# Attention 1: TensorE's order within a key block, with one maximum product behind each pair of score or value products

### What is the reference?

```python
q = _lowrank(xh, Uq, Vq, bq)
k = _lowrank(xh, Uk, Vk, bk)
v = _lowrank(xh, Uv, Vv, bv)
scores = jnp.einsum('bqhd,bkhd->bhqk', q, k) / DH ** 0.5
attn = jax.nn.softmax(scores, axis=-1)
out = jnp.einsum('bhqk,bkhd->bqhd', attn, v)
```

### Which lines change?

Only the order of TensorE's instructions within a block changes. Before, a block ran score pair 0, maximum 0, score pair 1, maximum 1, value pair 0, value pair 1, maximum 2, maximum 3. After, it runs score pair 0, maximum 0, value pair 0, maximum 1, score pair 1, maximum 2, value pair 1, maximum 3. The products, their operands, their waits and the programs of the other engines stay the same. In the last two units, which have no maximum products, the order goes from score 0, score 1, value 0, value 1 to score 0, value 0, score 1, value 1.

```diff
                         score(0)
                         maximum(0)
-                        score(1)
-                        maximum(1)
                         if isinstance(j, int) and j + e == 0:
                             pe.wait_ge(MX.mnTc, u + 1)
                             if u >= 2:
...
                             att1_clear(pe, bank)
 
                         att1_pv(pe, n, e, bank, 0)
+                        maximum(1)
+                        score(1)
+                        maximum(2)
                         att1_pv(pe, n, e, bank, 1)
-                        maximum(2)
                         maximum(3)
```

### Where does the old version spend its time?

How to read it: one execution, slowest core, us unless ns; L and a number is a source line. 1 busy time by engine, 2 the same in 40 slices (tenths; PEclk the granted TensorE clock), 3 DMA queues, 4 the chain that set the end, 5 groups by cost and what they waited for, 6 DMA issues and landing times.

```text
span 1302.4 us, 21331 instructions
## 1 busy us (share of the span) xinstructions
PE 1037.4 (80%) x7662; PEld 513.8 (39%) x7662; DVE 697.6 (54%) x1435; ACT 811.6 (62%) x1115; POOL 166.0 (13%) x147
## 2 busy tenths in 40 slices
PE   4767888888887777698644088688899998999998
PEld 3643242221217677665433055577322222222211
DVE  5555533121112333367756238698788887888601
ACT  5567969999994555465535111244566666666797
POOL 1000005400000000053520006200481000000000
PEclk9888989999999887857857578899899999999999
DMA  6000001200005544410009902366210000000000
GB/s 182 1 1 1 2 1 35 70 1 1 1 1 178 161 142 134 137 56 17 18 9 136 138 10 64 124 200 190 59 37 1 1 1 1 1 1 1 2 17 17
DMA packets 69552, 69.94 MB, mean 54 GB/s; under 512 B 8880, under 2 KB 55888, under 8 KB 69456
## 3 DMA queue, kind: packets, MB, share of 16 engines
q1 hardware_dynamic: 65296, 60.25, 18.0%
q0 software_dynamic: 4096, 8.40, 2.1%
q10 hardware_dynamic: 64, 0.01, 0.0%
HBM read 52.50 MB, written 16.06 MB: 53 GB/s over the span
## 4 chain that ended last, share of the span: by engine, by line
PE 50%; ACT 18%; DVE 13%; issue 10%; DMA 5%; POOL 2%; SPq 2%; ACTq 0%; DVEq 0%; POOLq 0%
ACT sb_ring L1999 9%; PE ps L1324 8%; PE ps L1249 7%; PE ps L1307 7%; PE ps L684 5%; DMA sb_xs<-xs_dram 2%; POOL xs_dram L1965 2%; DVE sb_mxp L1258 2%; PE ps L1070 2%; DVE sb_mxp L1266 2%; PE ps L795 2%; PE ps L1079 2%; DVE sb_ring L671 1%; DMA parts_dram<-sb_pT 1%; PE ps L940 1%
## 5 line engine op out<-in xcount | busy, mean ns | idle before, releaser
L1316 ACT ACTIVATE sb_ring<-ps 128x1024 f32<-128x1024 f32 x256 | 249.1, 1021 | 106.3 <-PE ps L1307 105.4
L1999 ACT ACTIVATE sb_ring<-ps 128x1024 f32<-128x1024 f32 (+1 forms) x288 | 255.4, 1029 | 26.2 <-PE ps L684 15.9
L1258 DVE TENSOR_REDUCE sb_mxp<-ps 128x512 f32 (+1 forms) x384 | 241.3, 684 | 55.6 <-PE ps L1249 55.6
L1249 PE MATMUL ps<-sb_stack 96*128 96x512 bf16 x512 | 186.2, 392 | 18.7 <-DVE sb_mxp L1266 10.9
L684 PE MATMUL ps<-sb_ring,sb_v_all 128*32 128x512 f32 (+3 forms) x1280 | 149.5, 548 | 17.7 <-DVE sb_ring L671 16.7
L1307 PE MATMUL ps<-sb_stack 98*128 98x512 bf16 x512 | 152.3, 384 | 11.1 <-DVE sb_mxp L1258 6.0
L1324 PE MATMUL ps<-sb_ring,sb_v_all 128*32 128x512 f32 x1024 | 138.1, 611 | 0.0
L658 PE MATMUL ps<-sb_stack 32*128 32x512 f16 (+3 forms) x640 | 93.3, 360 | 23.7 <-ACT sb_ring L1999 13.5
L1266 DVE TENSOR_REDUCE sb_mxp<-ps 128x1 f32<-128x512 f32 x128 | 82.5, 686 | 49.9 <-PE ps L1249 48.0
L1249 PEld LDWEIGHTS ps<-sb_stack 96*128 96x128 bf16 x512 | 45.6, 99 | 161.0 <-DVE sb_mxp L1258 107.5
L715 DVE COPY sb_oT<-ps 128x512 f32<-128x512 f32 x16 | 11.1, 691 | 151.0 <-PE ps L684 151.0
(11 more groups left out here) (246 smaller groups left out, 1495.8 us busy)
## 6 DMA issues: line engine op xcount, KB each, us to landing
sb_stack<-parts_dram SPq DMA_DIRECT2D x48, 128.0 KB, 6.6
sb_wup<-in_up SPq DMA_DIRECT2D x21, 256.0 KB, 2.6
sb_wdn<-in_dn SPq DMA_DIRECT2D x21, 256.0 KB, 3.0
sb_ring<-in_up SPq DMA_DIRECT2D x19, 256.0 KB, 2.6
sb_ring<-in_dn SPq DMA_DIRECT2D x19, 256.0 KB, 3.1
parts_dram<-sb_pT SPq DMA_DIRECT2D x8, 384.0 KB, 6.0
sb_wup<-in_up SPq DMA_DIRECT2D x15, 184.0 KB, 2.3
sb_xs<-xs_dram SPq DMA_DIRECT2D x40, 64.0 KB, 2.6
```

The lines of the kernel that those rows point to most:

```text
L1249: PE_.matmul(ps[:, bank, :], q1s[0:KS1, ds(hd + h0, 1), q0 + P * t:q0 + P * (t + 1)].rearrange("p o q -> p (o q)"), k1s[0:KS1, ds(hd + h0, ...
L1258: V.tensor_reduce(mxp[:, u % 2, ds(4 * hd + t, 1), kc:kc + 1], ps[:, max_bank(t, kc, spare)[0], :].unsqueeze(1), AX.X, ALU.max).then_inc(M ...
L1316: S_.activation(ring[:, 2 * par + w, :], ps[:, 2 * w:2 * w + 2, :].rearrange("p b n -> p (b n)"), ACT.Exp, scale=float(HD1) ** -0.5).then_ ...
L1999: S_.activation(ring[:, 2 * par + u, 0:2 * w].rearrange("p (h q) -> p h q", h=2), ps[:, 2 * ((2 * n + u) % 3):2 * ((2 * n + u) % 3) + 2, 0 ...
```

### What were the times without the change?

| | |
|---|---|
| median of 3 runs | 1307.16 us (1303.27 to 1307.4) |
| profiled execution, its own time | 1304.16 us |
| span of the profile | 1302.4 us |
| TensorE matmul busy | 1037.4 us (80%) |
| VectorE busy | 697.6 us (54%) |
| ScalarE busy | 811.6 us (62%) |
| value products of this attention (L1324) | 138.1 us busy, 1024 records |
| maximum products (L1249) | 186.2 us busy, 512 records |
| score products (L1307) | 152.3 us busy, 512 records |
| mean granted TensorE clock | 0.899 |

### What did the forecast say?

TensorE was taken to set the pace where the change acts. About 1307 us, plus 120 for split value pairs, less 15 of spared waits, gave 1412 us, range 1360 to 1445.

### What happened to the run time?

The edit cost 8.9% of the run time.

The time went from 1306.93 us to 1421.82 us (medians of 4 runs each, 1418.33 to 1428.42 after). The ratio is 1.0892, with a 95% interval of 1.0844 to 1.094: slower by 115 us.

The account below looks back on a forecast made before the run.

Parts of the forecast that it names:

- The reading: Value products on TensorE: four heads run side by side, so two heads alone take 0.85 to 1.0 us.
- twice 0.95 us for the pairs: TensorE, each block: two split value pairs cost about 0.95 us each, where all four products took 1.00 us.
- a second entry: TensorE, each block: entering value products a second time costs some 0.1 us, within about 1.0 us more a block.
- the 120 us that went into the sum: TensorE over 128 blocks: the added time used in the forecast sum, beside estimates of 128 and 109 us.
- a lower case of 109: TensorE over 128 blocks: 109 us more if a pair takes 0.85 us with no entry.
- 15 us of waits: TensorE ahead of the maximum products: of 18.7 us idle, some 15 us given back by their even spread.
- a longer block would spare VectorE's waits: VectorE's four reductions get a longer block, making the some 15 us given back to TensorE more sure.
- The way to the other side: Value pairs on TensorE keep their overlap and only spared waits remain, about 1290 us; faster was given 0.05.

### Why was the prediction right, and where its terms were off?

The prediction was 1412 us, in a range of 1360 to 1445, slower. Measured were 1421.82 us against 1306.93, 115 us or 8.9% slower.

**The main cause** is that the value products of four heads no longer run at the same time, while TensorE sets the pace of this attention (after the change it is busy in 480 of its 488 us). Each head writes its own 32 output columns. Before, the four products stood together and took 1.00 us; after, a full-width product stands between the two pairs, and each pair alone takes 0.98 us. A block with maximum products went from 2.84 to 3.91 us, one without from 2.11 on average to 3.04. The four products left together, but written to two groups of 32 columns instead of four, took 1.85 us, and the kernel 1403.21 us against 1302.48 before on that chip. That is nearly the same loss with no product between the pairs. The Trainium skill says in "TensorEngine Tiling (Array Packing)", Key Properties, that different tiles can run their weight loads and matmuls in parallel; the trace agrees, with 1.00 us on four groups and 1.85 us on two.

**How it was read ahead of time.** The prediction took it from two numbers of the page before: 1024 records of 611 ns each in 138.1 us of merged busy time, and groups of eight records in 1.07 us. It read from them that the four heads run side by side and that only the two passes of one head follow each other, so that two heads alone need nearly the stretch of four, 0.85 to 1.0 us. Two heads alone measured 0.98. The reading is right, though the ratio of 4.6 is more than four heads can give: records overlap a little even when their products follow each other. A full-width bf16 product is recorded for 0.38 us while the next one starts 0.22 us later, a ratio of 1.7 without any columns shared out.

**What TensorE pays for a block more.** The prediction put the price at twice 0.95 us for the pairs instead of 1.00 us for all four, and some 0.1 us for a second entry: about 1.0 us a block, 128 us over 128 blocks. Blocks that waited for nothing paid 1.07 us more: 3.91 against 2.84 with maximum products, and 3.04 without them against 1.97, the short block of the old order. Over 128 blocks that is an estimated 137 us, and the 120 us that went into the sum was some 17 us too small. About half of this is a pair of 0.98 us instead of 0.95; the rest is that 120 was taken between 128 and a lower case of 109. That lower case was reckoned wrong: twice 0.85 us instead of 1.00 is 0.70 us a block, or 90 us, and not 109. With 90 the middle, and the forecast with it, would have been about 10 us lower.

The part that is lost overlap is 0.84 us: a block on two groups of columns, all four products together, took 3.68 us against 2.84. The other 0.23 us of the 1.07 is what a second stretch costs by beginning and ending. It shows in two places: the first value product starts 0.31 us behind the last bf16 product where bf16 products follow each other at 0.22, and a pair keeps some 0.13 us that does not shrink with its columns (0.98 us at 512 columns, 0.56 at 256). The Trainium skill says in the same section that a change of tiling mode drains TensorE. The trace fits that, but no run parted a drain from other fixed costs, and 0.23 us a block is the small part here.

**What was given back.** The prediction counted 15 us of waits that TensorE would no longer have ahead of the maximum products. If 137 us were paid and this attention grew by 122, about 15 us came back, so the size was right. The source was right only in part. By the same estimate 10 us lie in the six units with maximum products (96 x 1.07 = 103 us against a growth of 92.7). There the page agrees: TensorE's idle time ahead of the maximum products fell from 18.7 to 13.1 us and ahead of the scores from 11.1 to 7.5, 9 us in all. What remains ahead of the maximum products is mostly the wait for the reductions of the stage before this attention (L1266: 10.7 us after, 10.9 before), where the change does not reach. The other 5 us (32 x 1.07 = 34 us against 29.5) lie in the two units that have no maximum products, and there the waits that went were for ScalarE. Before the change blocks looked like this:

```profile
1257.03 1.06 PE L1324 MATMUL ps<-sb_ring,sb_v_all 128*32 128x512 f32 x8
...
1258.03 1.35 PE L1307 MATMUL ps<-sb_stack 98*128 98x512 bf16 x4
1258.77 0.11 PEld L1307 LDWEIGHTS ps<-sb_stack 98*128 98x128 bf16 x2 [0.63 <-ACT sb_ring L1316]
1259.31 1.06 PE L1324 MATMUL ps<-sb_ring,sb_v_all 128*32 128x512 f32 x8
```

The weight load of the second score pair waits until an exponential has read the banks, and the block takes 2.28 us instead of 1.97. The four score products' records, 1.35 us in all, cover the wait, so that no idle time of TensorE is noted. Between 1229 and 1294 us of the span before, weight loads of the scores waited for an exponential 52 times; between 1319 and 1413 us after, twice. The prediction also held that a longer block would spare VectorE's waits. By itself it did not: on two groups of columns, in the old order, blocks of the kind that had waited still took 3.99 us where others took 3.68, while in the new order both kinds take 3.91.

**Why the forecast came so close.** With 137 us paid and 15 us given back the sum is about 1429 us, 17 above the forecast. The measured time lies only 10 above it, because the medians differ by 5 us less than the profiled executions and the rest of the kernel was 2 us shorter in the profile after. So the main mechanism was right, and the last few microseconds are luck.

**The way to the other side** was that pairs would keep their overlap and only the spared waits remain, 1290 us. It needed a pair to take half of 1.00 us. A pair takes 0.98.

**What did not cause it.** With one maximum product moved between the value pairs, and all scores and the other maximum products where they had been, the kernel took 1389.7 us, 87 more than before on its chip: the blocks with maximum products were already at 3.91 us, and those without stayed as they were, since nothing stood between their pairs; the 28 us that are missing to 115 are about the 29.5 us that the change cost in the latter. So the places of the scores are not the cause. With the value pairs together and three of the four maximum products ahead of them the kernel took 1319.59 us, so that order of the maximum products by itself cost some 17 us. A fixed price of each change between bf16 and value products is not the main cause either: the kernel on two groups of columns has as many such changes as the kernel before and took 101 us more. The granted clock was 0.99 to 1.00 in this attention before and after.

### What carries over to other kernels?

In this kernel matmuls that use only part of TensorE's output columns pay off as a group. So before an order is spread out, add up the record lengths of a line and compare with its merged busy time. A ratio below two says little, as full-width products that follow each other showed 1.7 here; the value products showed 4.5. Where the ratio is that large, the records run side by side, and a full-width product placed inside the group can make each part cost nearly the whole, as here 0.98 us for half of what took 1.00. Interleave between such groups, not inside them, and then look at which product the group stands behind, because it waits with it.

### What did the runs show of the hardware?

Two pairs that follow each other on the same columns take 1.85 us, less than twice the 0.98 us of a pair alone, so 0.11 us of beginning and ending is saved where the passes stand together. An order that kept the value products together and only moved bf16 products also cost 1.4% (1.03 to 1.69%): in most of each unit blocks of 3.28 and 2.84 us took turns, because in every second block the third maximum product waited for a bank that VectorE still read (it started 0.44 us late), and the value products behind it waited too.
